# A four-stage conditioned residual kernel: first loads and operations in a new order, sample 0's bias rows loaded directly, w_lo's first half in front of x2T_lo, diagonal behind w_hi, later language load

**Profile.** The page is one execution under the profiler, slowest core; times in us unless marked ns, Lnnn a source line. Parts: engine busy times, 40 slices in busy tenths (PEclk is TensorE's granted clock), DMA queues, the critical chain, the costliest instruction groups (busy, mean ns, idle before and its releaser), DMA issues.

```text
span 1195.5 us, 29696 instructions
## 1 busy us (share of the span) xinstructions
PE 1127.0 (94%) x6040; PEld 941.5 (79%) x6040; DVE 916.2 (77%) x1345; ACT 799.7 (67%) x1828; POOL 771.7 (65%) x793
## 2 busy tenths in 40 slices
PE   4879999999899999899998899999999999999996
PEld 2668878888788878788887788878887888788884
DVE  5757777877778787778787777777877778778786
ACT  3646666777677766667776676766676677667774
POOL 6256676666666676666675666766766666666664
PEclk8879999999899999999999899999998999989999
DMA  7777786878777778767768776788678677868772
GB/s 257 280 281 231 230 276 188 260 237 269 241 240 247 234 229 275 260 215 251 243 225 274 244 245 218 245 279 246 223 232 292 222 235 253 277 219 252 243 253 79
DMA packets 96847, 289.90 MB, mean 242 GB/s; under 512 B 11406, under 2 KB 12046, under 8 KB 78828
## 3 DMA queue, kind: packets, MB, share of 16 engines
q1 hardware_dynamic: 95756, 287.22, 73.7%
q10 hardware_dynamic: 864, 0.40, 0.1%
HBM read 253.74 MB, written 33.84 MB: 241 GB/s over the span
## 4 chain that ended last, share of the span: by engine, by line
PE 41%; SPq 34%; issue 15%; DMA 5%; DVE 2%; POOL 1%; ACT 1%; ACTq 0%; DVEq 0%; POOLq 0%
SPq L219 7%; PE ps_l L879 5%; PE ps_hT L948 5%; SPq L231 5%; PE ps_l L918 4%; PE ps_l L928 4%; PE ps_l L922 4%; PE ps_mix L907 4%; PE ps_l L896 4%; SPq L222 3%; SPq L234 3%; DMA b_in<-b 3%; SPq L225 2%; SPq L228 2%; PE ps_l L883 2%
## 5 line engine op out<-in xcount | busy, mean ns | idle before, releaser
L741 DVE TENSOR_TENSOR w_lo<-w_in,w_hi 128x1024 fp32r<-128x1024 f32 x256 | 313.4, 1265 | 0.0
L446 POOL TENSOR_TENSOR x<-x,beta_sb 128x512 f32<-128x512 f32 x128 | 175.2, 1369 | 165.8 <-DVE ps_y L776 150.1
L533 ACT ACTIVATE w_hi<-w_in 128x1024 fp32r<-128x1024 f32 x256 | 255.8, 1046 | 15.6 <-PE ps_l L922 14.9
L578 ACT ACTIVATE x3T<-ps_x3T,minus_bup 128x128 f32<-128x128 f32 x512 | 146.5, 368 | 84.1 <-PE ps_x3T L938 84.0
L416 POOL TENSOR_TENSOR w_in<-w_in,ident 128x512 f32<-128x512 f32 x128 | 164.6, 1286 | 54.8 <-DMA w_in<-W 54.6
L756 DVE TENSOR_TENSOR x2T_lo<-ps_mix,x2T_hi 128x512 fp32r<-128x512 f32 x128 | 88.4, 691 | 116.6 <-ACT x2T_hi L540 116.6
L422 POOL TENSOR_TENSOR x_lo<-x_in,x_hi 128x512 fp32r<-128x512 f32 x128 | 165.9, 1296 | 7.0 <-ACT x_hi L505 4.7
L879 PE MATMUL ps_l<-w_hi,x_hi 128*128 128x512 f32 x512 | 157.6, 432 | 6.3 <-issue 5.8
L433 POOL TENSOR_TENSOR rstd<-var_eps,minus_half 128x1 f32<-128x1 f32 x128 | 147.5, 1153 | 18.9 <-POOL var_eps L428 0.2
L907 PEld LDWEIGHTS ps_mix<-mix,x 128*128 128x128 f32 x1024 | 126.6, 194 | 34.3 <-issue 34.3
L948 PE MATMUL ps_hT<-x3T,w_in 128*128 128x128 f32 x1024 | 141.9, 284 | 10.9 <-ACT x3T L578 10.9
(11 more groups left out here) (108 smaller groups left out, 1917.5 us busy)
## 6 DMA issues: line engine op xcount, KB each, us to landing
w_in<-W SPq DMA_DIRECT2D x128, 1024.0 KB, 6.3
x_in<-xT SPq DMA_DIRECT2D x128, 256.0 KB, 4.8
w_in<-W SPq DMA_DIRECT2D x128, 256.0 KB, 2.7
b_in<-bias_rows SPq DMA_DIRECT2D x128, 256.0 KB, 5.8
out<-yb SPq DMA_DIRECT2D x128, 256.0 KB, 5.3
w_in<-W0T SPq DMA_DIRECT2D x8, 1024.0 KB, 5.0
wup_sb<-Wup SPq DMA_DIRECT2D x1, 2560.0 KB, 9.4
gamma_sb<-gamma SPq DMA_DIRECT2D x1, 2560.0 KB, 9.9
```

The lines of the kernel that those rows point to most:

```text
L446: pool.tensor_tensor(x3[s % X3B][:, :], x3[s % X3B][:, :], beta_sb[:, bass.ds(lang * D, D)], ALU.add)\
L533: act.activation(w2_hi[:, halves[n]], w2_in[s % WB][:, halves[n]], ACT.Copy).then_inc(w2_hi_made, 1)
L741: dve.tensor_tensor(w2_lo[:, half], w2_in[s % WB][:, half], w2_hi[:, half].bitcast(fp32), ALU.subtract).then_inc(w2_lo_made, 1)
```

**Timings so far.**

| what | value |
|---|---|
| median of 3 runs | 1192.44 us (1184.87 to 1194.69) |
| profiled execution, own time | 1197.32 us |
| its span in the profile | 1195.5 us, granted TensorE clock 0.971 |
| TensorE matmul (PE) busy | 1127.0 us, 94% |
| VectorE (DVE) busy | 916.2 us, 77% |
| ScalarE (ACT) busy | 799.7 us, 67% |
| GpSimd (POOL) busy | 771.7 us, 65% |
| DMA | 289.90 MB, mean 242 GB/s |

**Reference program.**

```python
W = weight[subject_id]; y0 = einsum('bnh,boh->bno', x, W) + b[:, None, :]      # L0, 8 subjects
x = x + y0
a = amplitudes ** delta_t; c = a*cos(f*delta_t); s = a*sin(f*delta_t)         # L1, pairs of tokens
x = x + stack([c*x0 - s*x1, s*x0 + c*x1])
x = x + einsum('bsd,bdh->bsh', x, W2[cat_ids]) + b2[cat_ids][:, None, :]      # L2, 64 categories
h = relu(x @ W1[lang] + b1[lang]); v = x + h @ Wup[lang] + bup[lang]          # L3, down 512->128 and up
x = x + (v - mean(v)) * rsqrt(var(v) + 1e-5) * gamma[lang] + beta[lang]
```

**Patch.** The loads of the start are issued in another order. The bias rows of sample 0 come straight from `b2` and `bup` and are added by GpSimd, and the loads of gamma and beta stand ahead of `step(0)`. `beta - bup` is computed by VectorE and stored by ScalarE's queue. Parts of the start's work move between engines and places. In each round the first half of w_lo is made before x2T_lo, the diagonal is made after w_hi, and TensorE reads the language, now held as a ready offset (language times D), after `l2` rather than ahead of `l0_front`.

```diff
-        ids = sb("ids", [1, 6 * B], i32)
+        ids = sb("ids", [1, 7 * B], i32)
+        bup_first = squares[:, :]
+        def language_offset(eng, s):
+            return eng.value_load(ids[0:1, bass.ds(6 * B + s, 1)], min_val=0, max_val=(L - 1) * D)
@@ SyncE @@
             load_w2(0, 0, 0)
-            sp.wait_ge(ids_made, 2)
+            cat = sp.value_load(icols[0:1, 2:3], min_val=0, max_val=K - 1)
+            sp.dma_start(b2_in[0][:, :], b2[bass.ds(cat, 1)]...).then_inc(first_bias_loaded, 16)
+            lang = sp.value_load(icols[0:1, 3:4], min_val=0, max_val=L - 1)
+            sp.dma_start(bup_first, bup[bass.ds(lang, 1)]...).then_inc(first_bias_loaded, 16)
+            sp.dma_start(wup_sb[:, :], Wup...).then_inc(wup_loaded, 16)
+            sp.wait_ge(ids_made, 3)
             load_x(1, 1, 1)
-            sp.dma_start(wup_sb[:, :], Wup...).then_inc(wup_loaded, 16)
             load_w2(1, 1, 1)
             load_x(2, 2, 2)
-            sp.wait_ge(bias_stored, 16)
-            load_b2(0, 0, 0)
-            load_b2(1, 1, 1)
             load_w1(1, 1, 1)
             load_w2(2, 2, 2)
+            sp.wait_ge(bias_stored, 16)
+            load_b2(1, 1, 1)
+            sp.dma_start(gamma_sb[:, :], table(gamma)).then_inc(gamma_loaded, 16)
+            load_x(3, 3, 3)
+            sp.wait_ge(beta_stored, 16)
+            sp.dma_start(beta_sb[:, :], table(beta_rows)).then_inc(beta_loaded, 16)
             load_w0(1)
-            load_x(3, 3, 3)
             load_w0(2)
             load_w0(3)
-            sp.wait_ge(beta_made, 1)
-            sp.dma_start(beta_rows, beta_in[0:L, :]).then_inc(beta_stored, 16)
-            step(0, 0, 0)
-            sp.dma_start(gamma_sb[:, :], table(gamma)).then_inc(gamma_loaded, 16)
-            sp.wait_ge(beta_stored, 16)
-            sp.dma_start(beta_sb[:, :], table(beta_rows)).then_inc(beta_loaded, 16)
-            for s in range(1, AHEAD):
+            for s in range(AHEAD):
                 step(s, s, s)
@@ GpSimd @@
             fold_w0(0)
-            rest_of_x(0)
             powers(slice(F // 2, F))
-            pool.wait_ge(rows_loaded, 16 * 5)
-            pool.tensor_tensor(beta_in[0:L, :], beta_in[0:L, :], bup_rows[0:L, :], ALU.subtract)...
+            pool.wait_ge(w0_lo_made, 4)
             fold_w2(0)
-            pool.wait_ge(ids_made, 2)
             rest_of_x(1)
+            pool.wait_ge(first_bias_loaded, 16 * 2)
+            pool.tensor_tensor(b2_in[0][:, :], b2_in[0][:, :], bup_first, ALU.add).then_inc(first_bias_made, 1)
+            pool.wait_ge(ids_made, 3)
...
+                if s == 0:
+                    for n in range(3, len(wup_parts)):
+                        rest_of_wup(n)
@@ ScalarE @@
             act.dma_start(bias_rows, bias_sum[:, :]).then_inc(bias_stored, 16)
+            act.wait_ge(beta_made, 1)
+            act.dma_start(beta_rows, beta_in[0:L, :]).then_inc(beta_stored, 16)
...
             make_diag(0)
+            act.wait_ge(ids_made, 3)
+            round_w0(1)
+            round_x(1)
+            act.wait_ge(wup_loaded, 16)
+            round_wup(0)
             round_w2(0, 0)
             round_w2(0, 1)
-            round_x(1)
-            act.wait_ge(wup_loaded, 16)
-            for n in range(2):
-                round_wup(n)
             round_x2T(0)
-            round_w0(1)
             make_diag(1)
+            round_wup(1)
+            round_wup(2)
...
                     round_x(s + 2)
-                    make_diag(s + 2)
                 if s == 0:
-                    for n in range(2, len(wup_parts)):
+                    for n in range(3, len(wup_parts)):
                         round_wup(n)
                 if s < LAST:
                     round_w2(s + 1, 0)
                     round_w2(s + 1, 1)
                 if s < LAST - 1:
+                    make_diag(s + 2)
                     round_w0(s + 2)
@@ VectorE @@
+            dve.wait_ge(x_hi_made, 1)
+            dve.tensor_tensor(x_lo[0][:, :], x_in[0][:, :], x_hi[0][:, :].bitcast(fp32), ALU.subtract)...
...
+                    dve.tensor_scalar(ids[:, 6 * B:7 * B], ps_x3T[0:1, 3 * B:4 * B], float(D), None, ALU.mult)\
+                        .then_inc(ids_made, 1)
...
+            dve.tensor_tensor(beta_in[0:L, :], beta_in[0:L, :], bup_rows[0:L, :], ALU.subtract)...
...
+            coefficients()
             split_w0(0, 1)
-            coefficients()
-            split_w0(1, 1)
             dve.wait_ge(coef_sorted, 1)
             dve.tensor_scalar(cos1[:, :], ps_hT[:, :], 1.0, None, ALU.add).then_inc(coef_made, 1)
+            split_w0(1, 1)
...
             for s in range(B):
+                rest_of_w2(s, 0)
                 rest_of_x2T(s)
-                rest_of_w2(s, 0)
                 rest_of_w2(s, 1)
...
@@ TensorE @@
-                if s == 1:
-                    pe.wait_ge(diag_made, 2)
...
             for s in range(B):
-                lang_before = language_of(pe, s - 1) if s >= 1 else None
                 if s < LAST:
                     l0_front(s + 1)
                 l2(s)
+                here = language_offset(pe, s - 1) if s >= 1 else None
                 if s < LAST:
                     l0_back(s + 1)
```

More of the change, by code:

```diff
@@ L154, in conditioned_residual_stack @@
         beta_made = sem("beta_made")
+        first_bias_loaded = sem("first_bias_loaded")
+        first_bias_made = sem("first_bias_made")
         beta_stored = sem("beta_stored")
@@ L292, in load_b2 @@
             def load_b2(s, k, j):
-                sample = sample_of(sp, s) if k > 0 else 0
+                sample = sample_of(sp, s)
                 if k >= BB:
@@ L327, in _ @@
             load_w2(0, 0, 0)
-            sp.wait_ge(ids_made, 2)
+            cat = sp.value_load(icols[0:1, 2:3], min_val=0, max_val=K - 1)
+            sp.dma_start(b2_in[0][:, :], b2[bass.ds(cat, 1)].rearrange("o d -> (o d)").partition_broadcast(P))\
+                .then_inc(first_bias_loaded, 16)
+            lang = sp.value_load(icols[0:1, 3:4], min_val=0, max_val=L - 1)
+            sp.dma_start(bup_first, bup[bass.ds(lang, 1)].rearrange("o d -> (o d)").partition_broadcast(P))\
+                .then_inc(first_bias_loaded, 16)
+            sp.dma_start(wup_sb[:, :], Wup.rearrange("p l d -> p (l d)")).then_inc(wup_loaded, 16)
+            sp.wait_ge(ids_made, 3)
             load_x(1, 1, 1)
-            sp.dma_start(wup_sb[:, :], Wup.rearrange("p l d -> p (l d)")).then_inc(wup_loaded, 16)
             load_w2(1, 1, 1)
             load_x(2, 2, 2)
-            sp.wait_ge(bias_stored, 16)
-            load_b2(0, 0, 0)
-            load_b2(1, 1, 1)
             load_w1(1, 1, 1)
             load_w2(2, 2, 2)
+            sp.wait_ge(bias_stored, 16)
[4 more added lines that the diff above has]
+            sp.dma_start(beta_sb[:, :], table(beta_rows)).then_inc(beta_loaded, 16)
             load_w0(1)
-            load_x(3, 3, 3)
             load_w0(2)
             load_w0(3)
-            sp.wait_ge(beta_made, 1)
-            sp.dma_start(beta_rows, beta_in[0:L, :]).then_inc(beta_stored, 16)
             def step(s, k, j):
@@ L419, in rest_of_x @@
             def rest_of_x(s):
+                pool.wait_ge(x_lo_made, s)
                 pool.wait_ge(x_hi_made, s + 1)
@@ L433, in inverse_deviation, with rest_of_wup @@
                 pool.tensor_tensor(rstd[:, :], var_eps[:, :], minus_half[:, :], ALU.pow).then_inc(rstd_made, 1)
+            def rest_of_wup(n):
+                pool.wait_ge(wup_hi_made, n + 1)
+                pool.tensor_tensor(wup_lo[:, wup_parts[n]], wup_sb[:, wup_parts[n]],
+                                   wup_hi[:, wup_parts[n]].bitcast(fp32), ALU.subtract).then_inc(wup_lo_made, 1)
             def rest_of_h(s):
@@ L440, in rest_of_h, with add_beta @@
                 pool.tensor_tensor(h_lo[:, :], h[:, :], h_hi[:, :].bitcast(fp32), ALU.subtract).then_inc(h_lo_made, 1)
-            def add_beta(s, lang):
+            def add_beta(s, here):
                 pool.wait_ge(x3T_done, s + 1)
                 pool.wait_ge(y_made, s + 1)
-                pool.tensor_tensor(x3[s % X3B][:, :], x3[s % X3B][:, :], beta_sb[:, bass.ds(lang * D, D)], ALU.add)\
+                pool.tensor_tensor(x3[s % X3B][:, :], x3[s % X3B][:, :], beta_sb[:, bass.ds(here, D)], ALU.add)\
                     .then_inc(x3beta_made, 1)
@@ L452, in _ @@
             fold_w0(0)
-            rest_of_x(0)
             powers(slice(F // 2, F))
-            pool.wait_ge(rows_loaded, 16 * 5)
-            pool.tensor_tensor(beta_in[0:L, :], beta_in[0:L, :], bup_rows[0:L, :], ALU.subtract).then_inc(beta_made, 1)
+            pool.wait_ge(w0_lo_made, 4)
             fold_w2(0)
-            pool.wait_ge(ids_made, 2)
             rest_of_x(1)
+            pool.wait_ge(first_bias_loaded, 16 * 2)
+            pool.tensor_tensor(b2_in[0][:, :], b2_in[0][:, :], bup_first, ALU.add).then_inc(first_bias_made, 1)
+            pool.wait_ge(ids_made, 3)
             fold_w2(1)
@@ L476, in _ @@
                 if s >= 1:
```

(57 more changed lines are left out.)

**Estimate beforehand.** The prediction took TensorE, busy 94% of the span, to bound the kernel. It summed 1192.4 - 13 (tables) - 1.4 (second diagonal) - 7 (language read) = about 1171 us, range 1158 to 1182 us.

**Effect.** About level: a run takes 0.4% less time than it did.

| | median of 20 runs | lowest to highest |
|---|---|---|
| before | 1191.71 us | 1184.87 to 1198.49 |
| changed | 1186.99 us | 1182.38 to 1191.19 |

The ratio is 0.996 (95% interval 0.9947 to 0.9974): a gain of 4.7 us, where 21 were forecast. The changed kernel's profiled execution took 1182.38 us (span 1180.6), the fastest of its 20, and that of before 1197.32 us, so the two profiles lie 15 us apart where the medians lie 5 apart. Sums over whole spans of this pair mislead; a single row is safer, and safest where a second profile repeats it.

The account below looks back on a forecast made before the run.

Parts of the forecast that it names:

- TensorE bounds this kernel: Whole kernel: TensorE's matmuls are busy 94% of the span, so a change gains only where TensorE stands still or has gaps.
- Gamma and beta loaded sooner: Start: tables issued some 15 us earlier remove TensorE's stands of 2.96 and 5.76 us and slow-clock loss, about 13 us.
- The wait for the second diagonal: Start, ahead of the second L0 front: dropping this wait takes away up to 1.44 us.
- The later read of the language: Each round's L0 front: four matmuls lose 0.10 us of their 1.17, 13 us in 127 rounds; about half counted, 7 us.
- w_lo's first half ahead of x2T_lo: Rounds: fills VectorE's 0.95 us wait for x2T_hi; x2T_lo still comes before its first reader; gives slack, not time.
- The strongest way to slower: Every round: x2T_lo behind w_lo comes some 0.2 us too late for TensorE, adding 25 us to 1178, for 1203 us.

**Why the forecast of 1171 us missed, and where the gain went.**

The change was worth about 19 us and gave 4.7, because the 10 instructions that it adds to SyncE's program ahead of SyncE's loop made each of the loop's nine jumps back longer (from the last load before a jump to the first behind it 4.4 us before and 5.9 after; up to the store behind them 7.3 and 8.5, some 11 us in nine), and SyncE, which issues nearly all loads, had next to no slack for it. With 8 instructions taken out again the changed kernel took 0.9844 of the kernel before, against 0.9965 for the unaltered change on the same chip: 14.5 us. 8 instructions put as dead weight into the kernel before made it 1.25% slower.

- **"TensorE bounds this kernel" is the step that failed.** It was read from TensorE's busy share of 94%. The chain of waits on the same page gave SyncE's queue 34% against TensorE's 41%. TensorE's twelve regular rounds take 12 x 8.44 = 101 us, and about 108 with a subject's change; SyncE's passes of twelve rounds took 106 to 109 us (the first 114), and by the profile SyncE itself waited only 28 us in 1100. The two are level, so what is added to SyncE shows. The sum had no term for SyncE at all.
- **Gamma and beta loaded sooner, forecast 13 us.** Where it was forecast, it came: the waits behind both tables went, the granted clock, 0.51 from 60 to 70 us before, was 1.00, and from sample 1's transpose to sample 3's it took 16.9 us instead of 30.0, 13.1 us less. What the sum put at nothing is the start ahead of that: sample 1's transpose came 2.4 us later in the first profile (0.1 to 4.4 us later in eight profiles of kernels with the new start), behind a 2.08 us wait for sample 1's x, which is now issued behind Wup, and a 1.87 us wait for x2T_lo. The whole new start, with short jumps, is worth 8.6 us (0.9928), where 13 + 1.4 = 14.4 were forecast. With only the tables put back behind the first step the changed kernel lost 6 us (1.0014 against 0.996): they were still issued 3 us sooner than before, and one wait of 2.17 us was left of the two.
- **The wait for the second diagonal, forecast 1.4 us,** went, but that wait of 2.08 us took its place.
- **The later read of the language, forecast 7 us.** The mechanism named for it failed: the four L0 front matmuls take 1.17 us as before, their equals 1.07, and the regular round is 8.44 us in both. What causes the 0.10 us was not tried. It gained in another place: ahead of the L0 front TensorE stood 12 times, 3.6 us together, in disturbed rounds of the kernel before, and never in six profiles of kernels with the later read. It was not put back alone, so its worth in time is open.
- **w_lo's first half ahead of x2T_lo, forecast to give slack and no time,** took time off where rounds are disturbed and added some where the subject changes. TensorE's waits for w_lo, 4.3 us from 80 to 1180 us before, are gone, and the small lengthenings of rounds fell from 13.4 to 3.9 us in the first pair of profiles (rounds after sample 3 up to 9.9 us long, over 8.44 each; 13.4 to 26.3 us in five profiles with the old order, 2.9 to 6.2 in five with the new). The waits for h_lo at the subject's changes grew, from 7.2 to 12.6 us with the old order to 13.7 to 27.9 with the new. With only this order put back the kernel had 0.9976 against 0.996, so 2 us are left of it.
- **All changes of the rounds together** gave 10 us once the jumps were short (0.9928 to 0.9844), by chance near the 7 us forecast from another cause. How those 10 us divide is open: VectorE's order seems to hold 2 us, and the move of the diagonal seems to cost 3 (put back alone, 0.9935 against 0.996).
- **The strongest way to slower, x2T_lo too late for TensorE in each round,** did not come: x2T_lo ends 0.8 us ahead of its reader at mid-run, though w_lo beside GpSimd's add of beta is slower (1.50 us in the mean, against 1.33 with the old order).

Sum in ratios: the start -8.6 us, the rounds -10.0 us, the jumps +14.4 us, together -4.2 us; measured were -4.7 us. Each term is a difference of two ratios and uncertain by 2 to 4 us, so the close sum is in part luck. Why the first two profiles did not tell this: one was of the longer executions of before and the other the fastest of after, and rounds where the subject changes differ by up to 4.6 us between two profiles of the changed kernel (14.8 and 19.4 us for the last of them). The row that told it is one that repeats within 0.4 us nine times over.

That the place of the loop, and not the work of the added instructions, makes the jumps longer is shown by the two kernels in which other instructions were added or removed. The trace shows where the time goes: SyncE stands 2.8 to 3.6 us right behind the branch in each of the ten profiles, and a second time ahead of one fixed instruction of the loop's first round, for 1.2 to 1.7 us where 4 or 6 instructions lie between the two stops and for 0.4 us where 12 or 14 do. Other distances were not tried. Counted up to the store of the result that makes 1.1 to 1.2 us at a jump, 10 to 11 us in nine, of the 11 to 15 that 8 instructions cost; the rest is open. The Trainium skill, page Runtime: NRT & Kernel Launch, section on instruction fetch mechanics, says that a taken branch to a target outside the window of instructions that are held forces a fetch of the target by DMA before the engine goes on. The trace agrees with its stop of 2.8 to 3.6 us right behind the branch; the runs show besides that the cost depends on the target's place.

**What to carry to other kernels.**

Before a forecast, read each engine's share of the chain and not only its busy time: an engine that issues all loads from a long loop can be level with TensorE while the busy table doesn't list it. When instructions are added ahead of a loop of such an engine, compare the time across its jump back, before and after, and up to a few issues behind it; if it grew, take instructions out or move them to another engine. A change that measures flat may be a gain with such a cost on top, so look for a row that repeats before giving up the gain.

**What the runs showed of the hardware.**

- SyncE's jump back over a body of some 580 instructions took 4.2 to 4.6 us in the three profiles with 272 or 274 instructions executed ahead of the loop's first w2 load, and 5.6 to 6.5 us in the seven with 280 or 282, nine jumps in each. Its stop right behind the branch was 2.8 to 3.6 us, a second one a few instructions on 0.4 or 1.2 to 1.7 us.
- GpSimd's 128x512 add took 1.28 us alone and 2.28 us beside VectorE's 128x1024 subtraction, which then took 1.7 to 1.9 us (1.22 alone). The Trainium skill, page SBUF — State Buffer, section SBUF: two separate sides, calls the port pair that both share an exclusive lock. The trace agrees: the add that began at 605.38 us, 1.13 us before the subtraction ended, took 1.00 us longer than alone.
- The kernel before had medians of 1191.71, 1198.73 and 1202.38 us in three series, the last two on two different chips: a spread of 0.9%, larger than the effect that was looked for.
